# First cross-attention as one block of eight steps on summed features, with another rounding in the network behind it

**Profile.** The page is one execution under the profiler, slowest core; times in us unless marked ns, Lnnn a source line. Parts: engine busy times, 40 slices in busy tenths (PEclk is TensorE's granted clock), DMA queues, the critical chain, the costliest instruction groups (busy, mean ns, idle before and its releaser), DMA issues. The chain is left out here.

```text
span 2307.9 us, 28543 instructions
## 1 busy us (share of the span) xinstructions
PE 1804.9 (78%) x9421; PEld 1149.2 (50%) x9425; DVE 1129.9 (49%) x1767; ACT 814.3 (35%) x1287; POOL 677.1 (29%) x468
## 2 busy tenths in 40 slices
PE   2655899999997796886279966982898996949990
PEld 1523444444445575345146745771343443948880
DVE  5576777767674676473233234555332443530012
ACT  4046344444444354663223324560010222602220
POOL 2210646789972200000011022000222443402215
PEclk9567899999998798897689987995899998559995
DMA  3000000000000000200821110007344885845433
GB/s 113 1 0 32 0 1 1 1 1 1 1 1 0 21 2 1 62 1 21 302 68 36 30 41 28 1 29 300 131 179 166 285 290 212 336 162 171 150 119 114
DMA packets 96935, 196.70 MB, mean 85 GB/s; under 512 B 19014, under 2 KB 59168, under 8 KB 96576
## 3 DMA queue, kind: packets, MB, share of 16 engines
q1 hardware_dynamic: 68704, 121.49, 14.2%
q0 software_dynamic: 21984, 73.55, 10.2%
q10 hardware_dynamic: 6144, 0.31, 0.2%
HBM read 131.61 MB, written 63.70 MB: 85 GB/s over the span
## 5 line engine op out<-in xcount | busy, mean ns | idle before, releaser
L1298 DVE TENSOR_REDUCE peak_l0nb<-aux_ps_l0nb 128x2 f32<-128x1024 f32 x123 | 149.8, 1218 | 103.5 <-PE aux_ps_l0nb L1050 103.5
L1219 ACT ACTIVATE probs_l0nb<-st_ps_l0nb 128x1024 f32<-128x1024 f32 x128 | 124.6, 1024 | 102.4 <-PE st_ps_l0nb L1081 102.4
L2752 PE MATMUL y_ps_l_up<-w_up_l3w,xT_l_up 128*128 x312 | 143.0, 602 | 6.0 <-issue 2.8
L2752 PE MATMUL y_ps_l_gate<-w_gate_l3n,xT_l_gate 128*128 x312 | 142.8, 602 | 0.4 <-issue 0.4
L2752 PE MATMUL y_ps_l_down<-w_down_l3n,xT_l_down 128*128 x624 | 142.0, 382 | 0.0
L1094 PE MATMUL out_ps_l0nb<-probs_l0nb,v_l0nb 128*64 128x512 f32 x512 | 135.3, 618 | 0.0
L2427 POOL DMA_INDIRECT xb_l_gate<-xn_scratch,tokengate_l3w x39 | 37.1, 951 | 297.1 <-issue 205.5
L2752 PEld LDWEIGHTS y_ps_l_down<-w_down_l3n,xT_l_down 128*128 128x128 f32 x624 | 116.6, 192 | 14.2
L1317 DVE TENSOR_TENSOR total_l0nb<-probs_l0nb 128x1024 f32<-128x1024 f32 x64 | 110.2, 1724 | 4.4 <-ACT probs_l0nb L1219 4.4
L2427 POOL DMA_INDIRECT xb_l2nb<-xn_scratch,token_l2n x23 | 22.1, 961 | 275.7 <-issue 148.2
L2796 DVE COPY yb_l_gate<-y_ps_l_gate 128x1024 f32<-128x1024 f32 x39 | 47.7, 1224 | 105.3 <-PE y_ps_l_gate L2752 105.3
(11 more groups left out here) (578 smaller groups left out, 4046.4 us busy)
## 6 DMA issues: line engine op xcount, KB each, us to landing
l_y_gate<-yb_l_gate SPq DMA_DIRECT2D x39, 512.0 KB, 3.2
l_y_up<-yb_l_up SPq DMA_DIRECT2D x39, 512.0 KB, 4.6
w_l2n<-L_ffn_w_dram SPq DMA_DIRECT2D x16, 1024.0 KB, 11.9
w_gate_l3n<-L_w_gateT_dram SPq DMA_DIRECT2D x8, 1024.0 KB, 11.9
w_up_l3w<-L_w_upT_dram SPq DMA_DIRECT2D x8, 1024.0 KB, 18.7
l_inter<-w_gate_l3n SPq DMA_DIRECT2D x16, 512.0 KB, 6.0
w_down_l3n<-L_w_downT_dram SPq DMA_DIRECT2D x8, 1024.0 KB, 10.6
l_y_down<-yb_l_down SPq DMA_DIRECT2D x39, 128.0 KB, 1.7
```

What stands on the lines that cost most here:

```text
L1219: nc.scalar.activation(probs[:, p % RING, :, :], st_ps[:, j, :, :], ACT.Exp, scale=DH ** -0.5)\
L1298: nc.vector.tensor_reduce(peak2[:, u % 2, r // 2, r % 2, :], row_banks(number)[0][:, :, :], AX.X, ALU.max).then_inc(aux_empty, 1)
L2752: last = nc.tensor.matmul(y_ps[:, r % 2, n * WIDE:(n + 1) * WIDE], xT[:, r % 2, c * P:(c + 1) * P], w[:, ds(e, 1), c, n * WIDE:(n + 1) * W ...
```

**Starting point.**

- median of 3 runs (lowest to highest): 2313.06 us (2307.43 to 2313.45)
- profiled execution, its own time: 2309.66 us
- profiled execution, span: 2307.9 us
- granted TensorE clock, mean of the span: 0.861
- busy: PE, DVE, ACT, POOL: 1804.9, 1129.9, 814.3, 677.1 us
- first score matmul of pass one / last addition of pass two ends: 60.91 / 139.25 us
- first hidden matmul / first output matmul: 153.43 / 184.16 us
- next layer's first instructions: 219.97 us

**Computes.**

```python
def bitnet_linear(x, W, b):
    w_scale = jnp.maximum(jnp.mean(jnp.abs(W)), 1e-05)
    qW = jnp.sign(W) * (jnp.abs(W) > 0.5 * w_scale).astype(W.dtype)
    i_scale = jnp.maximum(jnp.max(jnp.abs(x)), 1e-08) / 127.0
    qx = jnp.clip(jnp.round(x / i_scale), -128.0, 127.0)
    return jnp.einsum('...i,oi->...o', qx, qW) * (w_scale * i_scale) + b
...
fused = bitnet_linear(text_embeddings, W_txt, b_txt)          # 2 x 1024 x 256
for Wa, ba in ((W_att0, b_att0), (W_att1, b_att1)):
    kv = bitnet_linear(image_embeds, Wa, ba)                  # 2 x 77 x 128
    k = jnp.concatenate([kv, kv], axis=-1)
    attn = softmax(jnp.einsum('bse,bpe->bsp', fused, k) * inv_sqrt_e)
    fused = fused + 0.1 * jnp.einsum('bsp,bpe->bse', attn, k)
avg_img = jnp.mean(image_embeds, axis=1, keepdims=True)
concatenated = jnp.concatenate([fused, jnp.broadcast_to(avg_img, (b, s, e))], axis=-1)
h = jax.nn.relu(bitnet_linear(concatenated, W_f1, b_f1))      # 1024 wide
return bitnet_linear(h, W_f2, b_f2)
```

**Modification.** The two passes become one block of eight steps (two passes by four groups of 512 tokens). Since both halves of the keys are equal, the scores are taken from `sumT`, the sum of the two chunks of features, made by GpSimd at the end of the block before; one matmul per 128 tokens then does. The first pass updates only `sumT` (plus twice its output) and leaves its output in PSUM; the second pass accumulates on it, and the sum of both is added to `fusedT`. The factor 0.1 is applied within the scaling by the reciprocal. Scores of a step are issued three steps ahead. The marks and the ternary weights of the network are made in six pieces of 1024 columns. The maximum of the fused features is taken group by group in the loop. In the network block, hidden tiles run group by group (token groups outermost) and start when the first half is rounded. The hidden values are rounded by one write to bf16 with 128 added (between 128 and 256 bf16 holds whole numbers only); ScalarE does the even tiles and VectorE the odd ones, and a ninth matmul for each token tile, of -128 with the column sums of the second weights, takes the offset off.

```diff
+for n in range(N // NMM):                      # GpSimd, end of the block before
+    pool.wait_ge(txt_evac, N // NMM + n + 1)
+    queries = slice(n * NMM, (n + 1) * NMM)
+    nc.gpsimd.tensor_tensor(sumT[:, queries], fusedT[:, 0, queries], fusedT[:, 1, queries], ALU.add)\
+        .then_inc(text_summed, 1)
...
-        for a in range(2):
-            with ExitStack() as ctx2:
...
+            TG = NMM // P
+            QG = N // NMM
+            STEPS = 2 * QG
...
+            PIECES = [(i, slice(c, c + NET_COLS)) for i in NET for c in range(columns(i).start, columns(i).stop, NET_COLS)]
...
+                def scores(s):
+                    a, j = divmod(s, QG)
+                    b = j * NB // QG
+                    if s >= 2:
+                        pe.wait_ge(shifted, s - 1)
+                    if a:
+                        pe.wait_ge(updated, s - QG + 1)
+                    for t in range(TG):
+                        tok = (j * TG + t) * P
+                        last = nc.tensor.matmul(score(s)[:, t, :], sumT[:, tok:tok + P], kvT[:, a, b * KV:(b + 1) * KV],
+                                                start=True, stop=True)
+                    last.then_inc(scored, 1)
+
+                for s in range(2):
+                    scores(s)
+                pe.wait_ge(net_abs, len(NET))
+                nc.tensor.matmul(out_ps[:, QG - 1, 0:7], S.ones[:], abs_sum[:, :], start=True, stop=True).then_inc(net_sum, 1)
+                scores(2)
+                for s in range(STEPS):
+                    a, j = divmod(s, QG)
+                    b = j * NB // QG
+                    pe.wait_ge(normed, s + 1)
+                    if s >= 2:
+                        pe.wait_ge(probT_ready, s - 1)
+                    for t in range(TG):
+                        last = nc.tensor.transpose(turned_ps[0:KV, s % 2, t * P:(t + 1) * P], probs[:, s % 4, t, :], S.ident[:])
+                    last.then_inc(turned, 1)
+                    pe.wait_ge(probT_ready, s + 1)
+                    if s == QG - 1:
+                        pe.wait_ge(net_thr, 1)
+                    nc.tensor.matmul(out_ps[:, j, :], kvt[:, a, b, :], probT[:, s % 2, :], start=(a == 0), stop=True,
+                                     skip_group_check=True).then_inc(summed, 1)
+                    if s + 3 < STEPS:
+                        scores(s + 3)
...
+                    nc.vector.scalar_tensor_tensor(out=probs[:, s % 4, :, :], in0=probs[:, s % 4, :, :], scalar=0.1,
+                                                   in1=tot.unsqueeze(2).to_broadcast([P, TG, KV]), op0=ALU.mult, op1=ALU.mult)\
+                        .then_inc(normed, 1)
...
+                    if a == 0:
+                        nc.vector.scalar_tensor_tensor(out=sumT[:, queries], in0=out_ps[:, j, :], scalar=2.0, in1=sumT[:, queries],
+                                                       op0=ALU.mult, op1=ALU.add).then_inc(updated, 1)
+                    else:
                         for c in range(DC):
+                            step.done(nc.vector.tensor_tensor(fusedT[:, c, queries], fusedT[:, c, queries], out_ps[:, j, :], ALU.add))
+                        nc.vector.tensor_reduce(cat_parts[:, j:j + 1], fusedT[:, :, queries], AX.XY, ALU.max,
+                                                apply_absolute_value=True).then_inc(updated, 1)
...
+                for i in range(1, STEPS + 3):
+                    if 4 <= i < 4 + len(PIECES):
+                        dve.wait_ge(net_below, i - 3)
+                        step.done(ternary(*PIECES[i - 4]))
+                    if i < STEPS:
+                        soften(i)
+                    if 0 <= i - 1 < STEPS:
+                        normalise(i - 1)
+                    if i >= 3:
+                        update(i - 3)
...
-                nc.vector.tensor_reduce(parts[:, 0:1], fusedT[:, :, :], AX.XY, ALU.max, apply_absolute_value=True)\
-                    .then_inc(out_added, 1)
...
+                nc.vector.tensor_reduce(amax[:, CAT:CAT + 1], cat_parts[:, :], AX.X, ALU.max).then_inc(maxed, 1)
+                done(nc.vector.tensor_reduce(wide_sums[:, :], w8[:, columns(index["f2"])].rearrange("p (c d) -> p d c", c=FC), AX.X,
+                                             ALU.add))
+                nc.vector.tensor_copy(net_sums[:, :], wide_sums[:, :]).then_inc(net_summed, 1)
...
-                    for m in range(FC):
-                        dve.wait_ge(hid_round, n * FC + m + 1)
-                        nc.vector.tensor_scalar(hidq[:, n % 2, m, :], hid[:, m, n * NMM:(n + 1) * NMM], -ROUND, None,
-                                                ALU.add).then_inc(hid_q, 1)
+                    for m in range(1, FC, 2):
+                        nc.vector.tensor_scalar(hidq[:, n % 2, m, :], hid[:, m, n * NMM:(n + 1) * NMM], inv[:, HID:HID + 1], LIFT,
+                                                ALU.mult, ALU.add).then_inc(hid_q[1], 1)
...
-                    for m in range(FC):
-                        h = hid[:, m, n * NMM:(n + 1) * NMM]
-                        nc.scalar.activation(h, h, ACT.Copy, bias=ROUND, scale=inv[:, HID:HID + 1]).then_inc(hid_round, 1)
+                    if n >= 2:
+                        act.wait_ge(out_done, 4 * (n - 1))
+                    for m in range(0, FC, 2):
+                        nc.scalar.activation(hidq[:, n % 2, m, :], hid[:, m, n * NMM:(n + 1) * NMM], ACT.Copy, bias=LIFT,
+                                             scale=inv[:, HID:HID + 1]).then_inc(hid_q[0], 1)
...
-                pe.wait_ge(x_q, 4)
                 for i in range(FC * 4):
-                    m, n = i // 4, i % 4
+                    n, m = divmod(i, FC)
+                    pe.wait_ge(x_q, 2 + n // 2 * 2)
...
+                        nc.tensor.matmul(out_ps[:, t % 2, 0:D], offset[:, :], net_sums[:, :], start=True, stop=False)
                         for m in range(FC):
                             last = nc.tensor.matmul(out_ps[:, t % 2, 0:D], hidq[:, n % 2, m, j * P:(j + 1) * P],
-                                                    w("f2", m, 0, D), start=(m == 0), stop=(m == FC - 1))
+                                                    w("f2", m, 0, D), start=False, stop=(m == FC - 1))
```

More of the change, by code:

```diff
@@ L315, in l0_xattn @@
         fusedT = k.sb("fusedT", [P, DC, N])
+        sumT = k.sb("sumT", [P, N])
+        cat_parts = k.sb("cat_parts", [P, NB * 2 + 1])
         q = k.sb("q", [P, DC, N], BF16)
@@ L360, in threshold, with mark_below, ternary @@
             step.done(nc.vector.tensor_scalar(thr[:, 1, a:b], wscale[:, a:b], -0.5, None, ALU.mult))
[L362 to L369, removed]
+        def mark_below(i, cols=None):
+            cols = cols or columns(i)
+            return nc.gpsimd.tensor_scalar(below[:, cols], wf[:, cols], thr[:, 1, i:i + 1], None, ALU.is_lt)
+        def ternary(i, cols=None):
+            cols = cols or columns(i)
+            return nc.vector.scalar_tensor_tensor(out=w8[:, cols], in0=wf[:, cols], scalar=thr[:, 0, i:i + 1],
+                                                  in1=below[:, cols], op0=ALU.is_gt, op1=ALU.subtract)
         with ExitStack() as ctx2:
@@ L553, in _ @@
                 last.then_inc(kvt_done, 1)
-        for a in range(2):
-            with ExitStack() as ctx2:
[L558 to L580, removed]
-                    if a == 0:
[L583 to L630, removed]
-                        for c in range(DC):
[L632 to L650, removed]
@@ new lines, in l0_xattn, with score, _, soften @@
+        with ExitStack() as ctx2:
+            k2 = Scope(nc, ctx2, "_l0at")
+            TG = NMM // P
+            QG = N // NMM
+            STEPS = 2 * QG
+            score_ps = k2.ps("score_ps", [P, 2, NMM])
+            turned_ps = k2.ps("turned_ps", [P, 2, NMM])
+            out_ps = k2.ps("out_ps", [P, QG, NMM])
+            probs = k2.sb("probs", [P, 4, TG, KV])
+            probT = k2.sb("probT", [KV, 2, NMM])
+            peak = k2.sb("peak", [P, 2, TG])
+            total = k2.sb("total", [P, 2, TG])
+            (scored, shifted, exped, normed, turned, probT_ready, summed, updated, own, net_abs, net_sum, net_thr, net_below) = (
+                k2.sem(n) for n in ("scored", "shifted", "exped", "normed", "turned", "probT_ready", "summed", "updated", "own",
+                                    "net_abs", "net_sum", "net_thr", "net_below"))
+            block = ctx2.enter_context(nc.Block())
+            NET_COLS = 1024
+            PIECES = [(i, slice(c, c + NET_COLS)) for i in NET for c in range(columns(i).start, columns(i).stop, NET_COLS)]
+            def score(s):
+                return score_ps[:, s % 2, 0:TG * KV].rearrange("p (t k) -> p t k", k=KV)
+            @block.tensor
+            def _(pe):
+                def scores(s):
[31 more added lines that the diff above has]
+                        scores(s + 3)
+            @block.vector
+            def _(dve):
+                step = Steps(dve, own)
```

(74 more changed lines are left out.)

28 lines of the change are left out of this document (17 added, 11 removed).

**Predicted.** The prediction took a chain of engines, about 56 to 220 us of the span, to pass its change on to the kernel: 32 + 4.4 + 2 + 9 - 2.5 = 45, so 2313 - 45 = 2268 us, 2252 to 2284 in 8 cases of 10.

**Outcome.** Faster: a run takes 0.87% less time than it did.

The changed kernel takes 2289.65 us (median of 4 runs, 2288.37 to 2292.14) against 2310.24 us (4 runs, 2305.87 to 2313.45) of the kernel before on the same chip: a ratio of 0.9913, 95% interval 0.9891 to 0.9936. It is about 20 us faster; 42 were forecast from 2310.24, and 2289.65 lies above the range. The spans of the profiled executions are 2307.9 and 2288.9 us.

The account below looks back on a forecast made before the run.

Parts of the forecast that it names:

- the wait of 9.62 us: In attention: the DVE tensor_scalar of 9.62 us, ending with the long GpSimd mark, is gone; part of minus 32.
- The late start: Before attention: four GpSimd sums may hold DVE's short tensor_scalars of the key chain, as the mark did; plus 2.5 us.
- The maximum of 4.42 us: Behind attention: the maximum over the fused features leaves the chain, its parts being taken in the loop; 4.4 us gained.
- the strided sum of the second weights: Behind attention: this sum should mostly hide behind the all-reduce; no size of its own given.
- The output stage: Rounding before the second product runs on two engines in parallel; minus 9 us with the ninth matmul per tile counted.
- Its two terms, 2.5 and 5.5 us: Output stage: first output matmul 3 us after the scale instead of 5.5; DVE has 5.5 us less to do.
- Attention itself: The attention block: 46 us in place of 78.7, minus 32, with halved score matmuls.
- 7 of absolute sums: Head of attention: 7 us of absolute sums come first, within the estimate of 46 us.
- that end: End of attention: a tail of two updates, named within the 46 us without its own size.
- 37 of TensorE: Attention: what is left on PE, about 14 us of scores, 8 of transposes and 15 of outputs.
- 4.8 of waiting: Attention: some 0.6 us per step of PE waiting for the ScalarE copy.
- The start on half of the rounded columns: Network block: starting the network on half of the rounded columns gives 2 us.

**Why the gain was half of what was forecast.**

The direction was right and the size was not: about 20 us were gained where 42 to 45 were forecast. The parts that were forecast add up to 45 us; in the profiles the next layer starts 18.7 us earlier (201.38 in place of 220.07), and four steps make the difference.

**What made the kernel faster is attention: 53.96 us in place of 78.67.** Of the 24.7 us, 7 to 9 come from cutting GpSimd's marks into pieces of 1024 columns. With that alone the old kernel took 2301.0 us against 2310.7 (ratio 0.9958, 0.9946 to 0.9971), and its attention 69.77 us; with the marks made whole again the changed kernel's attention grew by 6.9 us. An operation of VectorE on eight columns had taken 9.62 us beside the single mark of 4096 columns; beside pieces it took 0.17 and 0.97. The other 16 to 18 us come from the eight overlapping steps on summed features together. Within them the one score matmul per tile in place of two is worth 9.5 us (63.50 us of attention with scores from two chunks), which leaves 6 to 8 us for the steps themselves. But the sums that make it possible delayed the start of attention by nearly as much, as told below. What is left of the 18.7 us is therefore above all the work of the pieces and of the overlapping steps.

**Right outcome, wrong cause: the wait of 9.62 us.** The prediction let it go because the factor 0.1 moves into another operation. With the factor folded alone the old kernel did not change (2312.07 us against 2312.55, ratio 0.9995), and the scaling itself was held for 8.52 us. What ended the wait was the cut of the marks into pieces, which the prediction did not count. The Trainium skill, "SBUF — State Buffer", section "Who interferes with whom", says that a VectorE operation with two inputs in SBUF contends with a GpSimd operation that reads SBUF, and that copies and tensor_scalar may as well, while tensor_reduce on this chip does not. The traces agree: the scaling (two inputs) was held for 8.52 us, the tensor_scalar for 9.62, and the reduction and the reciprocal beside the same marks took their usual 0.8 and 0.2 us.

**The late start, priced at 2.5 us, was 9.** The prediction expected GpSimd's four sums to hold VectorE. Instead they did not begin: GpSimd had just done an all-reduce and stood idle for 7.63 us before its first ordinary addition, and then took 4.91 us. Attention started at 69.87 in place of 60.91; 1.07 us of this was there ahead of the sums. With the two small all-reduces replaced by copies the sums began at once, and attention started at 65.08; with the sums on VectorE, at 65.46. The Trainium skill, "GPSIMD Engine Reference", section "Instruction dispatch", says that the first call of a newly loaded GpSimd kernel costs about 6 us (5.95 measured there) that no instruction of a profile shows. The traces agree in kind: from the end of one kind of work to the start of the other there are 5.8 to 7.6 us of "issue", and two all-reduces in a row have none; that it is a load of code is not shown by them. The row that would have told it was in the trace of before, where the same idle time of 7.41 us stands between an all-reduce and an addition (147.32 to 154.72):

```profile
146.94 0.38 POOL L676 PARTITION_ALL_REDUCE amax_all_l0x<-amax_l0x  x1 [35.52 <-issue]
154.72 8.84 POOL L680 TENSOR_TENSOR x_res<-x_res,bias_f_l0x 128x4096 f32<-128x4096 f32 x1 [7.41 <-issue]
```

The holding that I had priced is real: where the sums did run beside VectorE, three short operations took 3.8 in place of 0.85 us. In the changed kernel the late start hid it.

This start nearly eats what the sums give: with scores from two chunks attention starts 8.76 us earlier and lasts 9.54 us longer.

**The maximum of 4.42 us, counted in full, gave nothing.** From the first operation of the network block to its all-reduce it was 7.36 us before and 7.45 after. The all-reduce waited for GpSimd's change of work, which began when the block was entered, and the maximum had been hidden under it. With an unneeded all-reduce put into attention, the one of the network came 1.5 us after the maximum, and the hidden matmuls 3.6 us sooner after it, then bound by the strided sum of the second weights (3.57 us). So that sum was hidden as forecast, but only because the longer wait was there.

**The output stage, forecast at minus 9, gave 0.75.** Its two terms, 2.5 and 5.5 us, add up to 8 and not 9, but both were right: ScalarE and VectorE round in parallel, the first output matmul came 3.9 us after the second all-reduce (159.64 to 163.50) where it had been 6.6, and over 41 us VectorE was busy for 24.66 us in place of 30.07. But values rounded straight into one of two bf16 buffers must wait for the output matmuls of two groups earlier. Before, ScalarE rounded in place and waited for nobody. Its layernorm roots stand behind that rounding in its queue, and VectorE waited for two of them, 3.0 and 5.3 us, before it could go on adding tiles; TensorE stopped with it. With four buffers the kernel took 2285.08 us (ratio 0.9877), the 8.3 us were gone and the stretch took 32.6 us, where it had taken 41.7 with two buffers and 42.5 before. That is somewhat more than the forecast, and part of it is not what the forecast counted: the same matmul records took 3.3 us less at a granted clock of 0.88 in place of 0.79.

**Attention itself was forecast at 46 us and took 54.** The pace was about right: 37.9 us from the first transpose (80.53) to the last output matmul (118.42), all at a granted clock of 0.50, which is 1.2 GHz. What was mis-sized is what stands around it. The head up to the first transpose took 10.7 us, where 7 of absolute sums were counted, and VectorE's additions and maxima after the last output matmul took 5.4. The prediction's own terms left no room for that end, though it named it: 7 us of absolute sums, 37 of TensorE and 4.8 of waiting, less the 3.7 us of scores that run beneath the sums, are 45.1 of its 46.

**The start on half of the rounded columns, forecast at 2, gave 2.48.** This is the time from the first all-reduce to the first hidden matmul, 4.01 in place of 6.49 us.

In us: 6.5 of late start (9.0 less 2.5), 7.3 of attention (32 less 24.7), 4.5 of the maximum, 8.2 of the output stage, less 0.5 of the early start of the hidden matmuls, and 0.2 elsewhere, is 26.2; 45 - 26.2 is 18.8, which is the 18.7 of the traces.

What stays open is how the 6 to 8 us divide between the order of the steps, the folded factor and the finer tiles, and why gains made in this stretch did not reach the end of the kernel in full. With four buffers the next layer started 9.5 us earlier but the span was 5.3 us shorter; with the early all-reduce 5.2 us shrank to 1.9. In both, most of the loss stands in one later stage that the edit did not touch. In the second of them a cross-attention with the same work took 53.4 us at a granted clock of 0.60 in place of 50.1 at 0.74. In the first it was a stage of 37.8 us at 0.82 in place of 34.2 at 0.85, and TensorE's busy time grew by only 1.5 of those 3.6 us, so the clock is at most part of it. Why less clock was granted is not shown.

**What to carry to other kernels.**

Before a step is given to GpSimd, look in the trace at what it did just before and does next: here each change between all-reduces and ordinary work cost 5.8 to 7.6 us, free only where nobody waits, and a GpSimd operation of 10.63 us held a short VectorE one for 9.62, so it is cut into pieces. A term is worth its duration only if nothing else was running beneath it: before counting a removed operation in full, find the row that starts next and ask what else it was waiting for. When in-place work is turned into work through two buffers, follow the new wait through the whole queue of the engine that takes it; here it stood in front of eight layernorm roots.

**What the runs showed of the hardware that was not expected.**

- GpSimd, from ordinary work to an all-reduce: 5.80 to 6.14 us of idle time; from an all-reduce to ordinary work whose input was ready: 6.69 to 7.64 us. Between all-reduces with no other work between them it was ready in 0.1 us after its input.
- A VectorE operation with two SBUF inputs waited for a GpSimd mark just as a tensor_scalar did (8.52 and 9.62 us beside a mark of 10.63 us). The scaling ended 1.07 us ahead of the mark by the trace. Beside marks in pieces, the changed kernel's scaling, of half as many columns, took 0.48 us in most steps and 1.10 in one.
- TensorE was granted half its clock through the whole attention block although it was busy for 24.05 of 28 us in its middle (fp32 matmuls); it rose between 138 and 141 us (0.50 in the window from 135 to 138, 0.75 in the next, 1.00 from 141), after the bf16 matmuls of the network had begun at 135.29.
- The granted clock of a stage can differ between kernels that are alike in it: one later cross-attention took 50.09 us at 0.74 and 53.36 us at 0.60, with 170 and 171 matmul records that were busy for 36.49 and 42.24 us.
